# One pool of block buffers, planned engine orders and a row of the next sweep in the first, in a chain of seven products with a 5120 x 5120 matrix

**Profile.** How to read it: one execution, slowest core, us unless ns; L and a number is a source line. 1 busy time by engine, 2 the same in 40 slices (tenths; PEclk the granted TensorE clock), 3 DMA queues, 4 the chain that set the end, 5 groups by cost and what they waited for, 6 DMA issues and landing times.

```text
span 1417.5 us, 13704 instructions
## 1 busy us (share of the span) xinstructions
PE 1362.7 (96%) x5728; PEld 539.9 (38%) x5728; DVE 499.5 (35%) x734; ACT 438.6 (31%) x341; POOL 50.6 (4%) x55
## 2 busy tenths in 40 slices
PE   7987899999999998999999999999999999999997
PEld 5332343333333333444334444333333344434443
DVE  4997798542322222110011010232112533123334
ACT  1110122102244465555466555445563000000000
POOL 0000000010100000000000000000000000000001
PEclk8999899999999999999999999999999999999999
DMA  9999999999998855777667776477768577769893
GB/s 380 409 421 421 421 420 373 342 421 421 421 368 315 301 190 201 274 265 270 233 225 280 276 287 237 175 267 252 284 219 332 212 276 266 280 227 402 344 398 136
DMA packets 65404, 433.91 MB, mean 306 GB/s; under 512 B 12224, under 2 KB 12608, under 8 KB 12736
## 3 DMA queue, kind: packets, MB, share of 16 engines
q1 hardware_dynamic: 60064, 431.73, 80.0%
q10 hardware_dynamic: 5280, 1.31, 0.4%
HBM read 431.71 MB, written 1.31 MB: 305 GB/s over the span
## 4 chain that ended last, share of the span: by engine, by line
PE 84%; DMA 9%; DVE 6%; issue 1%; POOL 1%; SPq 0%; POOLq 0%; DVEq 0%
PE acc L539 37%; PE acc_next L528 24%; PE acc_next L539 15%; DMA slot<-in_A_natural 6%; PE nat L562 3%; DVE rowsums_then_x3T L672 2%; DMA slot<-in_A_transposed 2%; PE nat L564 1%; PE nat L570 1%; POOL row_rstd L460 1%; PE acc_next L513 1%; PE transposed L513 0%; PE nat L480 0%; PE transposed L549 0%; DMA par_sb<-in_par 0%
## 5 line engine op out<-in xcount | busy, mean ns | idle before, releaser
L539 PE MATMUL acc<-slot,features 128*64 128x512 f32 x2648 | 617.2, 606 | 28.8 <-DMA slot<-in_A_natural 18.9
L444 ACT ACTIVATE slot<-slot 128x2048 f32<-128x2048 f32 x180 | 342.1, 1908 | 426.4 <-DMA slot<-in_A_transposed 183.3
L528 PE MATMUL acc_next<-slot,features 128*128 128x512 f32 x792 | 344.7, 594 | 0.0
L539 PEld LDWEIGHTS acc<-slot,features 128*64 128x64 f32 x2648 | 184.5, 139 | 400.7 <-issue 335.3
L539 PE MATMUL acc_next<-slot,features 128*64 128x512 f32 x1008 | 237.2, 596 | 0.0
L528 PEld LDWEIGHTS acc_next<-slot,features 128*128 128x128 f32 x792 | 148.8, 190 | 186.7 <-issue 185.9
L672 DVE TENSOR_REDUCE rowsums_then_x3T<-slot 128x4 f32<-128x2048 f32 x85 | 191.2, 2282 | 28.7 <-DMA slot<-in_A_natural 28.1
L683 DVE TENSOR_TENSOR acc_sb<-acc,partial 128x512 f32<-128x512 f32 x45 | 31.1, 692 | 447.4 <-PE acc_next L528 280.8
L539 PEld LDWEIGHTS acc_next<-slot,features 128*64 128x64 f32 x1008 | 71.3, 137 | 141.7 <-issue 139.9
L685 DVE COPY acc_sb<-acc 128x512 f32<-128x512 f32 x25 | 17.2, 690 | 244.0 <-PE acc L539 244.0
L460 POOL TENSOR_TENSOR row_rstd<-row_square_sum,minus_half 128x4 f32<-128x4 f32 x50 | 50.3, 1007 | 1363.5 <-DVE row_square_sum L594 1363.5
(11 more groups left out here) (73 smaller groups left out, 405.1 us busy)
## 6 DMA issues: line engine op xcount, KB each, us to landing
slot<-in_A_transposed SPq DMA_DIRECT2D x315, 1024.0 KB, 5.0
slot<-in_A_natural SPq DMA_DIRECT2D x85, 1024.0 KB, 13.7
diagonal<-in_A_transposed SPq DMA_DIRECT2D x10, 1024.0 KB, 15.9
out<-features ACTq DMA_DIRECT2D x10, 128.0 KB, 7.7
diagonal<-in_x SPq DMA_DIRECT2D x1, 1024.0 KB, 5.1
diagonal<-in_x SPq DMA_DIRECT2D x1, 256.0 KB, 5.5
weights_sb<-in_weights SPq DMA_DIRECT2D x2, 112.0 KB, 4.9
vectors_sb<-in_vecs SPq DMA_DIRECT2D x1, 160.0 KB, 4.5
```

Of the source, the lines that this page charges most:

```text
L444: nc.scalar.activation(slot_sb[bufs[dst]["slot"]][:], source[:], ACT.Square).then_inc(squares_done, 1)
L528: last = nc.tensor.matmul(bank[:], feats[:, st["J"] * TC + q, low:low + 2, :].rearrange("p b d -> p (b d)"), a[:, q, :], start=NEXT in fir ...
L539: last = nc.tensor.matmul(bank[half, :], x_op[:, st["J"] * TC + q, :], a[:, q, :], start=part in first and q < 2, stop=ends_here and q >= 2)
```

**Timings so far.**

| what | value |
|---|---|
| time, median of 3 | 1417.25 us (1416.01 to 1422.07) |
| span of the profiled execution | 1417.5 us |
| TensorE (PE) busy | 1362.7 us, 96% |
| VectorE (DVE) busy | 499.5 us, 35% |
| ScalarE (ACT) busy | 438.6 us, 31% |
| data moved | 433.91 MB, mean 306 GB/s |
| block loads | 410 (315 transposed and 85 natural to the rotating buffers, 10 to the diagonal ones) |
| chain that ended last | PE 84%, DMA 9%, DVE 6% |

**Computes.**

```python
# x: 5120 x 64, adj = A: 5120 x 5120, all float32; W = A * A (element by element)
e  = concat(par_u[0]*par_u[1] * (diag_u[:,None]*x_u @ W_u) + x_u,
            par_i[0]*par_i[1] * (diag_i[:,None]*x_i @ W_i) + x_i)
h  = A @ (A.T @ e)                                      # sweeps 0 and 1
x1 = layernorm(x + layernorm(h)*gamma + beta + x)
y  = x1
for Wk, bk in ((W0, b0), (W1, b1), (W2, b2)):           # sweeps 2, 3 and 4
    y = (W @ y) @ Wk.T + bk
x2 = layernorm(x1 + y)
x3 = layernorm(x2 + 1.0 - 0.1*x2 - 0.01*sum(x2 * (A @ x2), axis=1))   # sweep 5
neigh = (A @ x3) / (sum(A, axis=1) + 1)                 # sweep 6
out = layernorm(x3 + concat(x3, neigh) @ L3_W.T)
```

**Patch.** The ten buffers for diagonal blocks and the eight rotating ones become one pool of 18, and a diagonal block is loaded anew in each sweep that uses it (466 block loads in place of 410). Sweep 0 turns 9 blocks in place of 15: the transposed blocks of row 0, which at once serve row 0 of sweep 1. That row is computed inside sweep 0, into a bank of its own. The block steps are listed by `work()`; `plan()` then plays the engines against each other with fixed costs (in units of one block step) and writes down an order for TensorE, VectorE, ScalarE and the loads, each engine taking what is ready at that moment. The program follows these orders with waits on constants. In sweeps 2 to 5 the one-pass form BOTH starts at the fifth row, not the fourth, and there are three banks for the current sweep's sums in place of two. The self term of the last layer (x3 with its weights) gets steps of its own, planned as soon as a row of x3 is there, and its copy moves from VectorE to ScalarE.

```diff
-SLOTS = 8
+SLOTS = 18
-SETTLED = 3
-EARLY = (5, 6, 7, 8, 9)
-EARLY_LOADS = {(4, 3): 5, (5, 3): 6, (6, 5): 7, (7, 5): 8, (8, 5): 9}
-KEPT_LOADS = {(0, 3): 0, (0, 4): 1, (0, 6): 2, (1, 1): 3, (1, 4): 4, (2, 3): 5, (3, 3): 6, (4, 3): 7, (5, 3): 8, (6, 3): 9}
+TURNED = {i: (0,) if i else () for i in range(NC)}
+ROWS_AHEAD = 1
+SETTLED = 4
...
+def work():
...
+    for i in range(NC):
+        rows = TURNED[i]
+        natural = [j for j in range(NC) if j not in rows]
+        for at, j in enumerate(natural):
+            step(0, i, j, THIS, block("natural", i, j))
+            r = at // 2
+            if r < len(rows):
+                if at % 2 == 0:
+                    ahead[rows[r], i] = b = block("transposed", rows[r], i)
+                    turns.append(dict(I=rows[r], J=i, block=b))
+                    turn_half(len(turns) - 1, 0)
+                else:
+                    turn_half(len(turns) - 1, 1)
+                    if (r, i - 1) in ahead:
+                        step(1, r, i - 1, THIS, ahead[r, i - 1])
+            if at >= 2 and at % 2 == 0 and r - 1 < len(rows):
+                step(0, i, rows[r - 1], THIS, None, turn=len(turns) - (1 if r == len(rows) else 2))
+        if i == NC - 2:
+            for r in range(ROWS_AHEAD):
+                for j in range(NC):
+                    if r not in TURNED[j]:
+                        ahead[r, j] = block("transposed", r, j)
+                        step(1, r, j, THIS, ahead[r, j])
+    for r in range(ROWS_AHEAD):
+        step(1, r, NC - 1, THIS, ahead[r, NC - 1])
...
+    for k in range(ROWS_AHEAD, NC):
+        i = k
+        own = {}
+        later = []
+        for at, j in enumerate(range(NC)):
+            own[j] = block("transposed", i, j)
+            step(1, i, j, THIS, own[j])
+            if j < k:
+                later.append(j)
+            if k < NC - 1 and at >= 5 and later:
+                j = later.pop(0)
+                step(1, i, j, NEXT, own[j], squared=True)
+        for j in later:
+            step(1, i, j, NEXT, own[j], squared=True)
+
+    for s in range(2, LAST):
+        this_w, next_w = MATRIX[s] == "W", MATRIX[s + 1] == "W"
+        order = ORDER[s]
+        waiting = []
+        for k, i in enumerate(order):
+            done = order[:k]
+            step(s, i, i, THIS, block("transposed", i, i), squared=this_w)
+            settled = SETTLED <= k < NC - 1
+            for j in done:
+                b = block("transposed", i, j)
+                if settled and this_w == next_w:
+                    step(s, i, j, BOTH, b, squared=this_w)
+                elif settled:
+                    step(s, i, j, NEXT, b, squared=next_w)
+                    step(s, i, j, THIS, b, squared=this_w)
+                else:
+                    step(s, i, j, THIS, b, squared=this_w)
+                    waiting.append((i, j, b))
+            if k in (SETTLED - 1, NC - 1):
+                for i, j, b in waiting:
+                    step(s, i, j, NEXT, b, squared=next_w)
+                waiting = []
+    for i in ORDER[LAST]:
+        for j in range(i, NC):
+            step(LAST, i, j, THIS, block("transposed", i, j))
...
+STEP, TURN_HALF, PROJECTION, SELF_TURN = 1.0, 0.6, 0.65, 0.35
+LOAD, LANDING = 1.45, 1.2
+SQUARE, TURN_COPY, ROW_SUM, COPY = 1.15, 0.95, 1.35, 0.45
+FINISH = {0: 0.5, 1: 6.5, 2: 0.4, 3: 0.4, 4: 4.2, 5: 5.2, 6: 3.8}
+SEEN = 0.15
+READY, MARGIN = 17.0, 0.5
+WINDOW = 60
...
+def plan():
...
+    def pe(now):
...
+        looked = 0
+        for at, k in enumerate(pending):
+            if looked == WINDOW:
+                break
+            looked += 1
+            if not step_ready(k, now):
+                continue
+            st = steps[k]
+            pending.pop(at)
+            pe_order.append(("step", k))
...
+    def dma(now):
+        if cursor[0] == len(load_order):
+            return None
+        b = load_order[cursor[0]]
+        reserve = 3 if any(sq["own"] and q in squares_left for q, sq in own_ahead(b)) else 0
+        if len([f for f in free if f[0] <= now + 1e-9]) <= reserve:
+            return None
+        slot = slot_at(now)
...
-        diag_sb = [sb(f"diagonal{i}", [P, TC, C]) for i in range(NC)]
...
-        acc = [ps(f"acc{q}", [P, C]) for q in range(2)]
+        acc = [ps(f"acc{q}", [P, C]) for q in range(3)]
...
-        tr = [ps(f"transposed{q}", [P, C]) for q in range(2)]
-        turn_banks = [acc_next[0], acc_next[1], tr[0], tr[1]]
+        turn_banks = [acc[2], aux]
...
+            for b in load_order:
+                blk = blocks[b]
+                slot_is_free(sp, blk["before"])
+                source = Anat if blk["kind"] == "natural" else At
+                sp.dma_start(slot_sb[blk["slot"]][:], source[blk["I"], blk["J"]]).then_inc(slot_loaded[blk["slot"]], 16)
...
+            for what, k in pe_order:
...
+                if what == "self turn":
+                    pe.wait_ge(x_ready, result_of(LAST - 1, k) + 1)
+                    if k > 0:
+                        pe.wait_ge(self_added, k)
+                    for q in range(TC):
+                        last = nc.tensor.transpose(aux[0:D, q * P:(q + 1) * P], feat[OPERAND[LAST]][:, k * TC + q, :], eye_sb[:])
+                    last.then_inc(x3_transposed, 1)
+                    continue
+                if what == "self project":
+                    pe.wait_ge(x3T_copied, k + 1)
+                    for q in range(TC):
+                        last = nc.tensor.matmul(aux_rows[:, q, :], x3T[:, q * P:(q + 1) * P], w_sb[0:D, W_SELF, :], start=True, stop=True)
+                    last.then_inc(self_projected, 1)
+                    continue
...
+            for what, k in dve_order:
```

More of the change, by code:

```diff
@@ L88 @@
 X_BUF = 1
[L91 to L102, removed]
-        else:
[L104 to L172, removed]
-                else:
[L174 to L218, removed]
@@ new lines, in result_of, with row_chunk, bank_before, block @@
+def result_of(s, i):
+    return s * NC + ORDER[s].index(i)
+def row_chunk(n):
+    return ORDER[n // NC][n % NC]
+def bank_before(n):
+    if n < NC:
+        return n - 2 if n >= 2 else None
+    if n < NC + ROWS_AHEAD:
+        return None
+    return n - 3 if n - 3 >= NC + ROWS_AHEAD else NC - 1
+def work():
+    steps, blocks, turns = [], [], []
+    def block(kind, i, j):
+        blocks.append(dict(kind=kind, I=i, J=j, square=None, copy=None))
+        return len(blocks) - 1
+    def step(s, i, j, part, b, turn=None, squared=False):
+        steps.append(dict(sweep=s, I=i, J=j, n=result_of(s, i), part=part, block=b, turn=turn, squared=squared, half=None))
+    def turn_half(t, h):
+        steps.append(dict(sweep=0, I=None, J=None, n=None, part=None, block=turns[t]["block"], turn=t, squared=False, half=h))
+    ahead = {}
+    for i in range(NC):
[23 more added lines that the diff above has]
+        step(1, r, NC - 1, THIS, ahead[r, NC - 1])
+    for r in range(ROWS_AHEAD):
+        for j in range(r):
+            step(1, r, j, NEXT, ahead[r, j], squared=True)
+    for k in range(ROWS_AHEAD, NC):
[37 more added lines that the diff above has]
+            step(LAST, i, j, THIS, block("transposed", i, j))
+    return steps, blocks, turns
@@ L225, in layers_kernel @@
     AX = mybir.AxisListType
-    steps, bufs, issue, turns, ends = plan()
+    steps, blocks, turns, squares, load_order, pe_order, dve_order, act_order, next_order, _ = plan()
     n_chunks = SWEEPS * NC
[L232 to L238, removed]
-            else:
-                before = [q for q in range(k) if steps[q]["buf"] == buf]
-                squares.append((buf, None, buf, before[-1] if before else None))
@@ L243, in row_chunk @@
[L243 to L274, removed]
@@ L275, in layers_kernel @@
-    rowsum_of_buf = {steps[k]["buf"]: q for k, q in rowsum_number.items()}
-    turned_use = {st["turn"]: k for k, st in enumerate(steps) if st["source"] == "turned"}
+    step_at = {k: q for q, k in enumerate(k for what, k in pe_order if what == "step" and steps[k]["half"] is None)}
+    sum_at = {b: q for q, b in enumerate(b for what, b in dve_order if what == "sum")}
+    square_at = {a[1]: q for q, a in enumerate(a for a in act_order if a[0] == "square")}
+    next_at = {n: m for m, n in enumerate(next_order)}
@@ new lines, in layers_kernel @@
+    opens, this_ends, next_ends = {}, {}, {}
+    for k in step_at:
+        st = steps[k]
+        opens.setdefault((st["n"], st["part"] == THIS), k)
+        if st["part"] != NEXT:
+            this_ends[st["n"]] = k
+        if st["part"] != THIS:
+            next_ends[st["n"]] = k
+    both_chunk = {st["n"] for st in steps if st["part"] == BOTH}
+    turned_use = {st["turn"]: k for k, st in enumerate(steps) if st["turn"] is not None and st["half"] is None}
+    of_block, of_square = {}, {}
@@ L278, in halves @@
+    for k in step_at:
+        st = steps[k]
+        b = st["block"]
+        if b is not None:
+            q = blocks[b]["square"]
+            if st["squared"] and squares[q]["own"]:
```

(211 more changed lines are left out.)

343 lines of the change are left out of this document (267 added, 76 removed).

**Outcome.** Run time went down by 2.6%.

The changed kernel takes 1381.53 us (median of 4 runs, 1381.19 to 1382.02), the kernel before 1416.63 us (median of 4, 1413.08 to 1422.07). The ratio is 0.9741, with a 95% interval from 0.9714 to 0.9769. The forecast of 1390 us was 8.5 us too high.

A forecast was written before the change was run, and what follows sets the result against it. Transfers were taken to bound sweep 0 and sweep 1 until row 4, TensorE the rest. 1417 - 17 (sweeps 0 and 1) - 6 (seam) - 6 (idle spots, self term) + 2 (imperfect orders) = 1390 us, between 1374 and 1408.

The forecast's parts named there:

- Transfers bound sweep 0 and the first rows of sweep 1: Sweep 0 to row 4 of sweep 1: loads set the pace, 141 x 2.49 + about 6 = 357 us, then TensorE.
- Sweeps 0 and 1 bring 17 us: End of sweep 1: reached at about 508 us against 525 us in the kernel before, a gain of 17 us.
- Six turns fewer count for nothing: Sweeps 0 and 1: 13 us of TensorE work saved, counted as nothing because transfers bound that stage.
- The seam before sweep 2 brings about 6 us: Between sweeps 1 and 2: TensorE's idle 5.8 us there go, a gain of some 6 us.
- The planned order fills the seam: Seam before sweep 2: the planned order has nine steps to fill TensorE's idle 5.8 us.
- Small idle spots and the self term bring 6 us: Later sweeps and last row: small idle spots go and the self term leaves the last row, about 6 us.
- 2 us back for orders that fit imperfectly: No place named: 2 us added to the forecast time because the fixed orders fit the chip imperfectly.
- The further loads cost nothing: Later sweeps: 45 further loads, 112 us of queue time, fit the queue's free share with 18 buffers; none on the path.
- the way to a slower kernel that the prediction named: Last sweep, 55 loads: starved by buffers freed late, ten more loads exposed cost 25 us, about 1430 us; slower overall 0.05.

**Why the kernel is faster, and where the prediction was right and wrong.**

The main cause: two kinds of lost time went. In sweeps 0 and 1, where the block loads set the pace, the queue of loads no longer pauses: in the kernel before it ran at 359 and 374 GB/s and not 421 for 80 us, which is 10.4 us. In the later sweeps TensorE, which sets the pace there, waited 15.6 us for other engines before and 2.5 us after, and the stretches at half clock behind such waits, 9.4 us, are gone. Compared by equal amounts of matrix work done, the changed kernel is 14.2 us ahead late in sweep 1, 23.8 us in sweep 2, 35.2 us late in sweep 5 and 37.7 us at the end (profiled spans of 1417.5 and 1379.8 us; the ratio of the times is 0.9741, 0.9714 to 0.9769).

**Transfers bound sweep 0 and the first rows of sweep 1: right, and shown from both sides.** The prediction counted 141 loads of 2.49 us until TensorE takes over, at 357 us; in the chain of the changed kernel the last transfer of this stage ends at 369.8 us, when the queue had brought some 145 blocks (worked out from its packets). So the price of a load was right and the point of change came four loads later. With six of the nine turns done twice (8.5 us more of TensorE work) the kernel took 1381.42 us against 1381.53, so TensorE's work there has no price. With the row of sweep 1 taken out of sweep 0 (9 loads more, 9 turns less) it took 1403.33 us, 21.8 us more, where 9 loads at full rate are 22.4 us. The Trainium skill, page "DMA: Bandwidth & Descriptors", section "Where 436 GB/s comes from", puts the ceiling of the ports at 435.2 GB/s, and the 421 GB/s that the windows show for 200 us on end are close under it. In the same section the Trainium skill has transfers between HBM and SBUF bound at about 358 GB/s; the windows of this kernel on one core show more, and the measurement decides. If 435.2 is the ceiling, more buffers could not have made a load much cheaper, only keep the queue from pausing.

**Sweeps 0 and 1 bring 17 us: near the 14.2 us measured, in part by luck.** The prediction had the changed kernel end sweep 1 at 508 us, with the nine steps that the last row does for the next sweep, and set that against 525 us before, where the last row's own steps end and two steps for the next sweep are still to come. With all steps of sweep 1 counted, the changed kernel is through at 516.2 us and the kernel before at 530.3 us: both times of the prediction were early, by 8 and 5 us, and most of that cancels. Nor is it a gain of fewer loads. Before row 5 of sweep 1 the kernel before needs 140 loads (its diagonal blocks and five others are held), the changed one 141. What differs is that the kernel before paused. Five of its eight rotating buffers held blocks for row 0 of sweep 1, and from 220 to 300 us its transfers ran at 359 and 374 GB/s and not 421, a loss of 10.4 us. With those five held blocks given up the gaps closed, but five more loads came, and the kernel before took 1422.75 us, 0.2% more than as it was. Running the row inside sweep 0 has it both ways: nine loads are shared and each is used at once. The other 4 us or so are open. With 10 buffers in the changed kernel the lead late in sweep 1 was 4.3 us smaller, so the pool may be a part of them, but the kernel before also had 18 buffers in all, and no run pooled them with nothing else altered.

**Six turns fewer count for nothing: right**, since six turns more changed the time by 0.1 us. The 13 us that the prediction gave them as TensorE work were too many: six turns added 8.5 us to its busy time.

**The seam before sweep 2 brings about 6 us: the mechanism right, the term too small.** VectorE takes 11.6 us to finish the last row, and the kernel before had two steps of other work left behind that row's projection. It waited 5.8 us. The prediction priced the wait alone. Behind it the granted clock was 0.50, the lower of its two levels, from 536 to 541 us and 1.00 from 542 us on, and the next two steps took 6.29 us and not 3.65. With five steps left over in the kernel before, and nothing else altered, the wait shrank to 0.65 us, the two steps took 3.65 us, and the kernel took 1410.39 us against 1419.89, 9.5 us less. The Trainium skill, page "TensorE: Matmul & The Clock Gate", section "What's actually happening", has the slow clock as the default that activity lifts; the trace agrees, with 0.50 after the wait and 1.00 after some 5 us of steps. So a wait of TensorE has to be priced with what follows it, here 5.8 + 2.6 us of the 9.6.

**The planned order fills the seam: only half right.** The nine steps left over come from the list of work, not from the planner's choice. With a planner that may take only the next step of the list, the seam still brought 8.5 us. That kernel took 1475.83 us all the same (one run), since in sweep 4 a step stood directly behind the squaring of its own block: 30 waits of about 2 us for ScalarE, and a granted clock down to 0.84. There the choice of a later step stands in for a lag that the kernel before had set by hand.

**Small idle spots and the self term bring 6 us: too small, 13.9 us measured.** 11.4 us came in sweeps 4 and 5. The kernel before waits 3.3, 1.8 and 1.0 us there, all for VectorE at the first rows of a sweep; as at the seam before sweep 2, steps right after the two longer ones ran at half rate for a while (two steps took 5.10 us and not 3.65 at 1108.5 us, the clock at 0.50 until 1111 us). The last sweep had 3.7 us of such waits, the changed kernel's 0.9 us. From 520 to 1280 us the changed kernel has TensorE busy for the whole 760 us, with no wait. The three banks, the later start of the one-pass form, the self term's own steps and the new list all act here, and which of them did it was not separated. Looking ahead was not it in sweep 5: the kernel whose planner takes only the next step lost less than 1 us there.

**2 us back for orders that fit imperfectly: not found.** The prediction took this off for safety, and no row had asked for it. In profiled spans the sum comes out as 3.6 us too little at the seam, 7.9 us too little for idle spots and self term, these 2 us, less 2.8 us too much for sweeps 0 and 1: 37.7 us and not 27. The medians of the times are 35.1 us apart, and from 1417 us down that leaves the forecast 8.5 us high.

**The further loads cost nothing: right, but only with the 18 buffers.** There are 56 of them, 6 in sweeps 0 and 1 and 50 in the later sweeps, not the 45 that the prediction counted there; 50 are 124.5 us of queue time. With 10 buffers the changed kernel took 1409.94 us, 28.4 us more, and from late in sweep 5 on it lost 19 us of that: the last sweep's 55 loads then bound it, with TensorE busy for 42.85 and 40.79 us of two windows of 50. This was the way to a slower kernel that the prediction named, at 25 us for loads left exposed; with 18 buffers TensorE waits 1.6 us for them. The margin is thin: loads run at 415 to 420 GB/s through most of the last sweep, and the chain that ended last goes through one of them up to 1361.2 us.

One window shows the seam before and after, 500 to 540 us: 34.20 us busy at a granted clock of 0.93 before, 40.00 at 1.00 after, while the queue of loads runs at 410 GB/s and not at 170.

**What to carry to other kernels.**

Find out first which resource a stage counts: where transfers run at their ceiling, count loads and the buffers that let them go on, and let the other engines do extra work in the waits that they have anyway. A buffer that holds a block for later can cost nearly as much as the load that it saves (10.4 against 12.4 us for five of them here). At a seam where a slow chain on another engine must end before the next stage starts, keep back independent work of at least that chain's length, and price an idle stretch of TensorE with the half-rate steps that follow it. Reloading data is free only as long as the pool is deep enough to carry the stage that needs the most loads per step; here that is the last one.

**What the runs showed of the hardware.**

In the run whose planner takes only the next step, waits of about 2 us stand between steps through most of sweep 4, and the granted clock of its 50 us windows from 900 to 1150 us is 0.90, 0.93, 0.84, 0.89 and 0.90. That is some 27 us at half rate beyond the 58.2 us of waits, of 91 us lost there in all. So waits well under the 5.8 us of the seam lower the clock too; in the kernel before a single one of 1.8 us at 918 us was followed by two steps of 2.81 and 2.77 us in place of 1.9.

One core read at 420 to 422 GB/s from 60 to 500 us while TensorE was busy all the time from 380 us on, with steps of 1.72 us as in stretches with slower transfers: neither slowed the other. With 10 buffers in place of 18 the rate was the same up to 420 us.
